# Cross-attention and mixture-of-experts layer on one core: the key bias term on GpSimd, TensorE's filler ahead of the context sums, the router weights' centring behind the scores

### What does this kernel compute?

```python
def channel_attention(qm, km, vm, scale):            # 4 heads of 32 channels
    scores = einsum('bhdn,bhen->bhde', qh, kh) * scale   # 32 x 32 per head, summed over tokens
    attn = softmax(scores, axis=-1)
    return einsum('bhde,bhen->bhdn', attn, vh)
def xattn(q, k, v):                                  # two maps: global and local
    att = channel_attention(q*wqg+bqg, k*wkg+bkg, v*wvg+bvg, scale) \
        + channel_attention(q*wql+bql, k*wkl+bkl, v*wvl+bvl, scale)
    return 2.0 * att * wp + bp
x = x + xattn(layernorm(x), ctx, ctx)
h = layernorm(x)
gates = top-2 of softmax(h @ router_w.T)             # 8 experts
x = x + sum over experts of gate * (gelu(h@wg.T+wg_b) * (h@w1.T+w1_b)) @ w2.T + w2_b
```

### What does the change do?

The t2 product moves from VectorE to GpSimd, with semaphores each way. On TensorE the fillers of each group (six, then two) are put ahead of the context sums, and RWSUM moves behind both groups' products. On VectorE the two small factors are made behind the normalised tokens, and the centring of the router weights (rwc) behind the subtraction of the maximum.

```diff
--- before.py
+++ after.py
@@ -222,7 +222,7 @@
         rw_ps = sem("rw_ps"); rwc_done = sem("rwc_done"); bc_done = sem("bc_done"); vT_done = sem("vT_done")
         var_done = sem("var_done"); rstd_done = sem("rstd_done"); nmr_done = sem("nmr_done")
         xn_dve = sem("xn_dve"); xn_act = sem("xn_act")
-        g_ps = sem("g_ps"); c33_done = sem("c33_done")
+        g_ps = sem("g_ps"); qsum_done = sem("qsum_done"); bias_done = sem("bias_done"); c33_done = sem("c33_done")
         s_done = sem("s_done"); exp_done = sem("exp_done"); attn_done = sem("attn_done")
         sT_done = sem("sT_done"); blk_act = sem("blk_act"); blk_dve = sem("blk_dve")
         att_ps = sem("att_ps"); xn2_done = sem("xn2_done"); tokens_out = sem("tokens_out")
@@ -334,6 +334,11 @@
 
             inverse_root(0)
             inverse_root(1)
+
+            for g in range(GN):
+                pool.wait_ge(qsum_done, 2 * (g + 1))
+                pool.tensor_tensor(t2[:, g], qsum[:, :, g * GB:(g + 1) * GB].unsqueeze(3).to_broadcast([D, 2, GB, HD]),
+                                   row[:, 1].unsqueeze(2).to_broadcast([D, 2, GB, HD]), ALU.mult).then_inc(bias_done, 1)
 
             for g in range(GN):
                 inverse_root(GN + g)
@@ -565,11 +570,6 @@
                 moments(g, 0.5)
                 variance(g)
 
-            v.wait_ge(small_in, 16)
-            v.tensor_scalar(bq_sum[:], col[:, 2:4], float(P), None, ALU.mult).then_inc(factors, 1)
-            v.tensor_scalar(wp2[:], col[:, 4:5], 2.0, None, ALU.mult).then_inc(factors, 1)
-            v.wait_ge(rw_ps, 1)
-            v.scalar_tensor_tensor(out=rwc[:], in0=RWSUM, scalar=-1.0 / D, in1=rw, op0=ALU.mult, op1=ALU.add).then_inc(rwc_done, 1)
             for g in range(GN):
                 gs = slice(g * GB, (g + 1) * GB)
                 v.wait_ge(c_in[g], 16)
@@ -586,28 +586,33 @@
                 return a[:, g].unsqueeze(2).to_broadcast([D, 2 * GB, HD])
 
 
+            v.wait_ge(small_in, 16)
+            v.tensor_scalar(bq_sum[:], col[:, 2:4], float(P), None, ALU.mult).then_inc(factors, 1)
+            v.tensor_scalar(wp2[:], col[:, 4:5], 2.0, None, ALU.mult).then_inc(factors, 1)
             v.wait_ge(factors, 2)
             for g in range(GN):
                 v.wait_ge(g_ps, GB * (g + 1))
                 for m in range(2):
-                    k = mark(v.tensor_scalar(part(qsum[:, m], g), G[g][:, :, HD], col[:, m:m + 1], bq_sum[:, m:m + 1],
-                                             ALU.mult, ALU.add))
+                    v.tensor_scalar(part(qsum[:, m], g), G[g][:, :, HD], col[:, m:m + 1], bq_sum[:, m:m + 1],
+                                    ALU.mult, ALU.add).then_inc(qsum_done, 1)
                 v.wait_ge(bc_done, 2 * (g + 1))
                 for m in range(2):
                     last[g] = mark(v.scalar_tensor_tensor(out=s[:, g, m], in0=G[g][:, :, 0:HD], scalar=col[:, m:m + 1],
                                                           in1=part(bc[:, m], g), op0=ALU.mult, op1=ALU.add))
-                after(k)
-                v.tensor_tensor(t2[:, g], qsum[:, :, g * GB:(g + 1) * GB].unsqueeze(3).to_broadcast([D, 2, GB, HD]),
-                                by_head(row[:, 1]), ALU.mult)
                 after(last[g])
                 last[g] = mark(v.tensor_tensor(s[:, g], s[:, g], by_head(row[:, 0]), ALU.mult))
 
-            both(lambda g: v.tensor_tensor(s[:, g], s[:, g], t2[:, g], ALU.add))
+            for g in range(GN):
+                after(last[g])
+                v.wait_ge(bias_done, g + 1)
+                last[g] = mark(v.tensor_tensor(s[:, g], s[:, g], t2[:, g], ALU.add))
             both(lambda g: v.tensor_reduce(smax[:, g], flat(s, g), AX, ALU.max))
             for g in range(GN):
                 after(last[g])
                 v.tensor_tensor(flat(s, g), flat(s, g), over(smax, g), ALU.subtract).then_inc(s_done, 1)
 
+            v.wait_ge(rw_ps, 1)
+            v.scalar_tensor_tensor(out=rwc[:], in0=RWSUM, scalar=-1.0 / D, in1=rw, op0=ALU.mult, op1=ALU.add).then_inc(rwc_done, 1)
 
             def total(g):
                 v.wait_ge(exp_done, g + 1)
@@ -858,8 +863,6 @@
             warm(14, 6)
 
             pe.wait_ge(ones_col, 2)
-            pe.wait_ge(small_in, 16)
-            pe.matmul(RWSUM, ones[:], rw, start=True, stop=True).then_inc(rw_ps, 1)
 
             def ctx_sums(g):
                 pe.wait_ge(c_in[g], 16)
@@ -869,8 +872,8 @@
                 mm.then_inc(csum_ps, 1)
 
             for g in range(GN):
+                warm(6 - 4 * g, 6)
                 ctx_sums(g)
-                warm(6 - 4 * g, 6)
                 pe.wait_ge(c33_done, g + 1)
                 for b in range(GB):
                     n = g * GB + b
@@ -880,6 +883,8 @@
                         mm = pe.matmul(G[g][hs, b, :], xn[:, n, hs], c33[:, n, h, :], start=True, stop=True)
                     mm.then_inc(g_ps, 1)
 
+            pe.wait_ge(small_in, 16)
+            pe.matmul(RWSUM, ones[:], rw, start=True, stop=True).then_inc(rw_ps, 1)
             pe.wait_ge(bp_in, 16)
             pe.wait_ge(ident_done, 1)
             for i in range(4):
```

### What did one profiled run look like?

One profiled execution on the slowest core, in us unless ns is written; L12 is line 12 of the kernel. 1 busy time (PEld: TensorE's weight loads), 2 busy tenths in 40 slices (PEclk: granted clock), 3 DMA queues, 4 the chain that ended last, 5 costly groups with the idle time before them and its releaser, 6 DMA issues.

```text
span 112.3 us, 2707 instructions
## 1 busy us (share of the span) xinstructions
PE 103.5 (92%) x886; PEld 90.0 (80%) x886; DVE 92.3 (82%) x307; ACT 60.5 (54%) x165; POOL 60.2 (54%) x76
## 2 busy tenths in 40 slices
PE   6979997996989599999999999999999999988990
PEld 2335845982537599999999999999999999987990
DVE  5788996649896898999999999899999999968580
ACT  0519625569606656666666666666666666550541
POOL 7870000047007773778777777777777777730000
DMA  2999999950501121021112122122113331113824
GB/s 67 274 346 419 425 415 425 417 243 5 198 6 25 53 48 29 23 54 48 51 48 54 48 48 48 51 54 48 48 48 48 54 51 47 47 50 66 290 70 140
DMA packets 6992, 13.84 MB, mean 123 GB/s; under 512 B 1137, under 2 KB 4338, under 8 KB 6978
## 3 DMA queue, kind: packets, MB, share of 16 engines
q1 hardware_dynamic: 4016, 9.50, 22.7%
q0 software_dynamic: 1440, 3.04, 11.3%
q10 hardware_dynamic: 1522, 1.12, 3.4%
HBM read 11.08 MB, written 2.59 MB: 122 GB/s over the span
## 4 chain that ended last, share of the span: by engine, by line
PE 71%; DVE 16%; DMA 5%; issue 3%; ACT 1%; DVEq 1%; SPq 1%
PE ps L996 19%; PE ps L984 18%; PE ps L980 17%; DMA cc<-ctxn 5%; PE ps L906 3%; PE ps L1016 3%; PE ps L855 3%; PE ps L967 2%; PE ps L1032 2%; PE ps L920 2%; DVE pick L730 1%; DVE lane_lhs L682 1%; DVE ws L756 1%; DVE s L597 1%; PE ps L913 1%
## 5 line engine op out<-in xcount | busy, mean ns | idle before, releaser
L469 ACT ACTIVATE act<-ps,ws 128x128 f32<-128x128 f32 x92 | 33.8, 368 | 24.0 <-PE ps L980 20.4
L984 PE MATMUL ps<-xT,ws 128*128 128x128 f32 x184 | 35.9, 277 | 1.5 <-DVE hT L809 1.5
L809 DVE SCALAR_TENSOR_TENSOR hT<-ps,ws,act 128x128 f32<-128x128 f32 x92 | 31.2, 350 | 6.1 <-ACT act L469 0.9
L980 PE MATMUL ps<-xT,ws 128*128 128x128 f32 x184 | 35.6, 275 | 0.2 <-ACT xT L450 0.2
L354 POOL DMA_INDIRECT xg<-tokens_dram,src_i x22 | 23.3, 1061 | 13.0 <-DVE src_i L746 6.6
L359 POOL DMA_INDIRECT results_dram<-y,dst_i x21 | 24.8, 1183 | 8.9 <-issue 5.5
L984 PEld LDWEIGHTS ps<-xT,ws 128*128 128x128 f32 x184 | 27.9, 192 | 2.1 <-DVE hT L809 2.1
L980 PEld LDWEIGHTS ps<-xT,ws 128*128 128x128 f32 x184 | 27.9, 192 | 0.6 <-issue 0.6
L996 PE MATMUL ps<-ws,hT 128*128 128x128 f32 x184 | 24.4, 276 | 0.4 <-DVE y L776 0.4
L756 DVE COPY ws<-w_all 128x1672 f32 x22 | 22.8, 1035 | 0.9 <-DVE expert_i L752 0.9
L996 PEld LDWEIGHTS ps<-ws,hT 128*128 128x128 f32 x184 | 22.4, 192 | 0.6 <-DVE y L776 0.6
(11 more groups left out here) (156 smaller groups left out, 107.0 us busy)
## 6 DMA issues: line engine op xcount, KB each, us to landing
w_all<-wpack SPq DMA_DIRECT2D x8, 836.0 KB, 13.5
tokens_dram<-xn SPq DMA_DIRECT2D x2, 272.0 KB, 2.2
cc<-ctxn SPq DMA_DIRECT2D x2, 256.0 KB, 5.8
cc<-ctxT SPq DMA_DIRECT2D x1, 512.0 KB, 6.7
cc<-results_dram SPq DMA_DIRECT2D x2, 256.0 KB, 4.7
cc<-results_dram ACTq DMA_DIRECT2D x2, 256.0 KB, 5.0
xg<-tokens_dram,src_i POOLq DMA_INDIRECT x22, 2.9
results_dram<-y,dst_i POOLq DMA_INDIRECT x21, 2.5
```

The costliest lines, as they stand in the source:

```text
L469: sc.activation(act[:, t % 2, c, :], gate_of(FC * t + c), ACT.Gelu, bias=ws[:, t % SLOTS, 2 * F + c:2 * F + c + 1]).then_inc(act_done, 1)
L809: v.scalar_tensor_tensor(out=hT[:, t % 2, c, :], in0=up_of(FC * t + c), scalar=ws[:, t % SLOTS, 2 * F + FC + c:2 * F + FC + c + 1], in1=ac ...
L980: pe.matmul(gate_of(k), ws[:, w, c * P:(c + 1) * P], xT[:, q, :], start=True, stop=True).then_inc(gate_ps, 1)
L984: pe.matmul(up_of(k), ws[:, w, F + c * P:F + (c + 1) * P], xT[:, q, :], start=True, stop=True).then_inc(up_ps, 1)
```

### How fast was the old version?

| | before |
|---|---|
| median of 3 runs | 113.73 us (113.49 to 113.81) |
| profiled execution | 114.04 us, span 112.3 us |
| TensorE (PE) busy in the span | 103.5 us, 92% |
| VectorE (DVE) busy | 92.3 us, 82% |
| ScalarE (ACT) busy | 60.5 us, 54% |
| GpSimd (POOL) busy | 60.2 us, 54% |
| first addition of t2 to the scores starts | 13.02 us |
| first attention product starts | 18.51 us |

### What was expected?

VectorE's serial chain through the scores was taken as the bound, TensorE's fillers almost level. Key bias (0.4 us) and earlier products (0.2) put VectorE 0.6 us ahead; 0.45 us passed on to the end gave 113.3 us, range 112.9 to 113.9.

### Faster or slower?

New time over old: 1.0041, so close to no change.

The changed kernel takes 114.16 us (median of 20 executions, 113.09 to 114.58) beside 113.42 us for the kernel before (20 executions, 113.18 to 113.88). The ratio is 1.0041, 95% interval 1.0021 to 1.0060: slower by 0.4%, where 113.3 us was forecast. Its executions spread over 1.5 us, those of the kernel before over 0.7. They lie unevenly, seven of the twenty at 113.09 to 113.59 us and thirteen at 113.75 or above, so the loss is 0.74 us by the medians and under 0.5 by the means (113.92 against 113.45) and the ratio.

A forecast was written before the change was run, and what follows sets the result against it.

The forecast's parts named there:

- VectorE gets back 0.4 us from the key bias: In VectorE's score steps: the key bias product on GpSimd saves 2 x 0.21 = 0.4 us over the groups.
- The fillers end near 7.6 and the context sums come about 0.1 us later: At TensorE's start: six fillers (1.47 us) moved in front fill idle time, delaying the context sums by about 0.1 us.
- its 0.45 us: At the kernel's end: of VectorE's 0.6 us lead at the softmax, 0.45 us is passed on.
- The six fillers gone from between sums and products bring the products 0.2 us forward: Between context sums and first group's products on TensorE: without the fillers, products come near 9.6 us, 0.2 earlier.
- the next limit: ScalarE's normalised tokens, ahead of the first group's products: 0.1 us later, the second ending near 9.45 us.
- TensorE's later backlog takes back a part: TensorE before the attention: ten fillers end near 17.1 instead of 16.8 us, later than the attention is ready (16.5).
- The way to slower that was named, a falling clock after 8 us: TensorE, almost idle 8.0 to 9.4: clock falls, fillers and additions slow, attention 1 us or more late, 114.8 us; slower 0.13.

### Why was the prediction wrong?

The main cause: with all twenty start-up fillers in front, TensorE's unused products end later than the context lands, and hold back the context sums. They ended at 8.08 us in the changed kernel's trace, the chain of waits opens with their 7.04 us, and a copy that waits for the same context started at 6.79, 1.2 us ahead of the sums. With the fillers put back behind the sums, and all the rest of the change left in, the kernel took 113.19 us instead of 114.16; with the order of the change and only fifteen fillers in front it took 113.11.

- **"VectorE gets back 0.4 us from the key bias": right.** From the first query sums to the attention products it is 8.63 us in the two traces with the product on VectorE and 8.20 to 8.22 in the six with it on GpSimd: 0.42 us. Moved alone, it gave 113.11 us against 113.47 (ratio 0.9973, 0.9954 to 0.9993); taken out of the change, it made 114.16 into 114.51, a step in the same direction but not clear of noise.
- **"The fillers end near 7.6 and the context sums come about 0.1 us later": wrong, and this step failed first.** It took the speed-up of the fillers from one trace, where the weight loads came 0.43 us apart until 5.29 us. In the changed kernel's trace they did so until 6.14 us; in other runs of the same start the last slow one came as early as 3.58 us. Each slow filler more puts off the end by 0.21 us. In the old order the products waited for landing data behind the first fourteen, which hid that difference; twenty in a row show it.
- **The same step measured the delay against a late landing.** In the trace before, the context sums started at 7.44 us, right behind a context that landed at about 7.40. In runs in which nothing else held them back they started at 6.48 (fifteen fillers), 6.62 (key bias alone) and 7.10 us (fillers put back). Against those, 8.01 us is 0.9 to 1.5 us late, not 0.1. That trace was of an execution of 114.04 us, while its kernel's median was 113.73 over three executions and 113.42 over twenty. The forecast took its 0.45 us off 113.73; off 113.42 it would have said 112.97.
- **"The six fillers gone from between sums and products bring the products 0.2 us forward": wrong.** From the start of the context sums to VectorE's first query sums it is 2.44 us before and 2.41 in the changed kernel. ScalarE makes the bias term (0.63 us) and then normalises every second batch of tokens before TensorE can finish the group, and that takes as long as the fillers did: TensorE waited 1.13 us for those tokens. The forecast had named these tokens as the next limit and had their distance from the sums about right (1.9 us, measured 1.95); what it made too short was the rest, the last batch's eight products, which end 0.36 us behind the tokens and not 0.15. What was taken out was parallel to the real path; what was put in front lay on it.
- **"TensorE's later backlog takes back a part": wrong, but it cost nothing.** The forecast had the late fillers, pushed back by the router sum, end behind the point at which the attention is ready. (Its own figures, ten fillers ending at 17.1 us and four of 1.04 in all, add up to 18.14, not 18.05.) They do run later: the last fourteen start at 15.18 us instead of 14.47. But the attention products still waited 0.27 us for ScalarE's blocks, and 0.32 us in the run with fifteen fillers, where VectorE was earliest in this order; the full 0.42 us of the key bias arrived. The moves of the router sum and its centring have no price that the runs resolve: with the fillers put back the kernel took 113.19 us, with the key bias product alone on GpSimd 113.11.
- **The small factors had no place in the forecast.** The change makes them between the normalised tokens and the query sums. In the changed kernel's first trace they cost nothing, as VectorE waited 1.10 us there for TensorE. Where the fillers ended early, VectorE's own chain decided, from the landing of x through GpSimd's inverse roots, and with the factors in it the last stretch took 0.77 us instead of 0.51.
- **The way to slower that was named, a falling clock after 8 us, is not what happened.** The additions to the attention's banks behind the gap take 0.59 us a pair as before, and 0.60 in the run with fifteen fillers. The clock did matter, but at the start, where its rise is late.
- **Spread.** The changed kernel's 1.5 us comes, as far as its three traces show, mainly from the fillers (ends of 7.08 to 8.08 us); a late landing of the tokens is a second source, seen in one trace that was 0.44 us later than its fillers explain. With fifteen fillers ten executions lay within 0.35 us.

The two parts of the change together: about 1.0 us lost by the fillers, 0.35 to 0.42 us won by the key bias. By medians that leaves 0.6 to 0.7 us, and 0.74 was measured. By means, which the changed kernel's uneven executions pull down, the fillers' loss is 0.6 to 0.8 us and the measured sum, like the ratio of 1.0041, under 0.5 us.

### What carries over to other kernels?

Fillers that keep TensorE awake were free here only where the next real product would wait anyway. Put ahead of a product that waits for a load, they have to end before the earliest landing, reckoned with the latest speed-up seen, and not with the one trace at hand; a chain of waits that opens with them shows that they don't. A gap between two products may be closed by another engine's work as well, so look what else runs beside a filler before counting its removal as a gain.

### What did the runs show of the hardware?

TensorE's rate changes at another moment in each execution. With identical instructions from 1.04 us on, the fillers' weight loads pass from 0.43 us apart to about 0.22 at 4.0 to 4.3 us in one trace of the changed kernel, and only after 6.14 in another. Where the key bias product alone was moved to GpSimd they do so already after 3.58. That is the passage from 1.2 to 2.4 GHz, as each filler has 512 columns; the granted clock that the profile prints is 1.00 throughout, so it is seen in the fillers' spacing alone. Weight loads of the third trace of the changed kernel, and the fast ones of the kernel with the key bias product alone on GpSimd:

```profile
4.00 0.15 PEld L860 LDWEIGHTS ps<-ones_bf 128*128 128x128 bf16 x1 [0.28 <-issue]
4.33 2.26 PEld L860 LDWEIGHTS ps<-ones_bf 128*128 128x128 bf16 x11 [0.17 <-issue]
```

```profile
3.58 1.48 PEld L860 LDWEIGHTS ps<-ones_bf 128*128 128x128 bf16 x7 [0.28 <-issue]
```

The Trainium skill, "TensorE: Matmul & The Clock Gate", Part 1, says that the moment is not tied to the start of a kernel and gives about 500 ns either way; the traces agree with the first and show 2.6 us between the earliest and the latest (3.58 and 6.14).

A GpSimd product of 128 x 256 float32 elements took 0.61 to 0.62 us in all six traces that have one, against 0.41 to 0.42 for the same product on VectorE. The Trainium skill, "GPSIMD Engine Reference", section 3.1, has an addition of two float32 tensors of 2048 elements per partition at 1.96 times VectorE's time; here the product takes 1.5 times.
